# State-space stage of a Mamba and mixture-of-experts block: the last residual gates in the next chunk, the delta sums a step earlier, an eighth C product on GpSimd

## The chip, the cores and the metric

The kernel runs on one NeuronCore of one Trainium2 chip. The metric is the device time of one execution in microseconds (us), the median of several. The engines are called by the names of the profile: PE (TensorE, with its weight loads as PEld), DVE (VectorE), ACT (ScalarE), POOL (GpSimd) and SP (SyncE, which here only issues transfers). Each runs its own program in order, and they wait for one another by semaphores.

## The reference

The input is x of shape (4, 256, 64, 64). The first half of the layer is the stage that is changed:

```python
x = x + mamba(_ln_c(x), ...)             # over 4 sequences of 4096 positions, 512 inner channels, 16 states
u, res = split(in_proj(xs)); u = silu(conv4(u) + conv_b)
dt, Bm, Cm = split(x_proj(u), [16, 32])
delta = softplus(dt_proj(dt) + dt_b);  deltaA = exp(delta * A);  deltaBu = delta * Bm * u
state = deltaA * state + deltaBu;  y = sum_n(state * Cm)
out = out_proj((y + u * D) * silu(res))
```

The second half normalizes the tokens, computes a graph attention over 1,048,576 edges that chooses two of four experts for each of 16,384 tokens, runs the experts and adds the result. The change does not touch it.

## The kernel before

The function `mamba` works on 32 chunks of 512 positions. A chunk's recurrence is 16 **steps** (`STEPS`): four blocks d of 128 channels by four groups of 4 states. A step holds four scans q (32 channels by 4 states on the 128 partitions, 512 positions), so a chunk has 64 scans, numbered e. For step s of a chunk:

- POOL makes the scans' input (`inputs`, L768: hb<-delta_du_by_state,b_by_state). It runs two steps ahead: input s+2 comes before what POOL does for step s. The ring `hb` has four buffers, so input s waits until the total of step s-4 has been read (`summed`).
- ACT makes the decay of each scan (`decay`, L1107: da<-..., one `Exp` into one of three PSUM banks, `DA_OF`), and after the last scan of a step copies its last column (`carries`, L1121: carry<-hb), at place q=2 of the step after it.
- DVE scans (L856).
- The product with C is made in place on hb: by DVE for the steps in `BY_VECTOR` (L839, from a PSUM tile c_spread that PE fills by L964; it stands between scans q=2 and q=3 of the next step) and by POOL for the others (`outputs`, L773, from c_by_state; it waits for `carried`).
- PE sums over the states (`total`, L982: psy<-hb,fold, 8 profiled matmuls). After each fourth step DVE gates (`gate`, L845), and ACT seeds psy with u*D (`seed`, L1115).

Laid over the steps of chunk i are the pieces of chunk i+1 that come ahead of its recurrence (`PRE`) and those of chunk i-1 that come behind (`POST`). Three tables place them: `PE_ORDER` (name, step, PSUM slot psg0 to psg2) for PE, `ACT_AT` (name: step, q) for ACT, and `VEC_MID`/`VEC_END` for DVE. A PE piece waits until the earlier piece in its slot has been read. PRE of one chunk: mean, centre, square, var, rstd, norm; u0 to u3; four conv pieces with `u_silu`; dbc, dt0 to dt3, each followed by softplus on ACT (`soft`, L1060 to L1065: Abs, Relu, Exp, Ln) and by a PE matmul that adds the logarithm to psg (`delta_sum`, L969), after which DVE makes delta*u (du, L833) and ACT copies delta (copy, L1071); res0 to res3 with `res_silu` (L1044, L1045: table load, two Silu, table load back). SP replicates delta and delta*u over the states with 16 transfers for each d.

`bodies` runs chunk -1 (PRE alone) and chunk 0, then a hardware loop of 15 turns with two chunks each (odd, then even), then chunk 31 and a last POST. The "seam" below is the place from step 15 of one chunk to step 1 of the next.

Of the kernel before, what the change touches and what calls it, by code (L numbers as in the profile page):

```python
# [6 lines left out]
ACT = mybir.ActivationFunctionType  # L7
# [72 lines left out]
def sort_edges(nc, edge_src, edge_dst, keys_dram, src_dram, dst_dram, placed_dram, repeats_dram, counts, leaf, bound, repeats, early, w, s_idx, idx_loaded, gather):  # L80
# [5 lines left out]
    with ExitStack() as ctx:  # L86
# [84 lines left out]
        with nc.Block() as block:  # L171
# [373 lines left out]
STEPS = DT * NG  # L545
# [4 lines left out]
LOG_EXP = "natural_log_exp_and_others"  # L550
# [8 lines left out]
PRE = ["mean", "var"] + [f"u{d}" for d in range(DT)] + [f"conv{d}" for d in range(DT)] + ["dbc"] \  # L559
    + [f"dt{d}" for d in range(DT)] + [f"res{d}" for d in range(DT)]  # L560
POST = ["out0", "out1", "mean2", "var2", "h"]
PE_ORDER = [("mean", 0, 0), ("var", 1, 1), ("out0", 1, 2), ("out1", 2, 0), ("u0", 3, 1), ("u1", 3, 2), ("mean2", 4, 0),
# [3 lines left out]
PE_STEP = {name: step for name, step, _ in PE_ORDER}  # L566
SLOT = {name: slot for name, _, slot in PE_ORDER}
BY_VECTOR = sorted([s for s in range(STEPS) if s % 2 == 1] + [8])
BY_GPSIMD = [s for s in range(STEPS) if s not in BY_VECTOR]
PE_SUM = {10: 0, 11: 1, 12: 2, 13: 3}  # L570

VEC_MID = {"centre": 1, "centre2": 5, "du0": 11, "du1": 12, "du2": 13, "du3": 14}
VEC_END = {"norm": 2, "norm2": 8}

ACT_AT = {"square": (2, 1), "rstd": (2, 3), "x2_0": (3, 3), "x2_1": (4, 2), "u_out0": (4, 3), "u_out1": (5, 0), "u_out2": (5, 3), "u_out3": (6, 1),
# [3 lines left out]
OF_POST = ("x2_0", "x2_1", "centre2", "norm2", "square2", "rstd2", "h_out")  # L579


def mamba(nc, x_dram, w, tables, bc_dram):


    with ExitStack() as ctx:
# [6 lines left out]
        u, sres = pair("u", [P, DT, T]), pair("sres", [P, DT, T])  # L592
# [17 lines left out]
        psg = [ctx.enter_context(nc.psum_tensor(f"psg{k}", [P, T], F32)) for k in range(3)]  # L610
# [6 lines left out]
        pre_full, post_full = sem("pre_psum_full"), sem("post_psum_full")  # L617
        centred, squared, rstd_made, normed = sem("centred"), sem("squared"), sem("rstd_made"), sem("normed")
        upre_made, u_made, res_made, dbc_out = sem("upre_made"), sem("u_made"), sem("res_made"), sem("dbc_out")
# [12 lines left out]
        class Body:  # L632


            def __init__(self, i, next_pair, par, scan=True, pre=True, post=True, before=()):

                self.i, self.next_pair, self.par, self.scan, self.pre, self.post = i, next_pair, par, scan, pre, post
                self.pair, self.nxt = next_pair - par, 1 - par
                self.order = [n for n, _, _ in PE_ORDER if (pre if n in PRE else post)]
                self.before = before  # L640

            def has(self, name):
                return self.post if name in OF_POST else self.pre

        whole = [n for n, _, _ in PE_ORDER]

# [10 lines left out]
        pre_at = lambda n, name: n * len(PRE) + PRE.index(name) + 1  # L657
# [3 lines left out]
        with nc.Block() as block:  # L661
# [130 lines left out]
            def _(dve):  # L792
# [42 lines left out]
                def outputs(k, s):  # L835

                    dve.wait_ge(carried, k * STEPS + (s + 1))
                    dve.wait_ge(cp_made, k * len(BY_VECTOR) + (BY_VECTOR.index(s) + 1))
                    v.tensor_tensor(hb[s % 4][:, :, :], hb[s % 4][:, :, :], cp[:, None, :].to_broadcast([P, QB, T]), ALU.mult).then_inc(products_v, 1)  # L839
# [19 lines left out]
                def run(b):  # L859
                    for s in range(STEPS):  # L860
# [11 lines left out]
                        if s == 0 and b.post:  # L872
                            outputs(b.i - 1, STEPS - 1)
                        elif s - 1 in BY_VECTOR and b.scan:
                            outputs(b.i, s - 1)
# [8 lines left out]
            def _(pe):  # L884
# [77 lines left out]
                def spread(b, s):  # L962

                    mm(cp[:, :], sel[LANES:2 * LANES, s % NG, :], bc[b.par][LANES:2 * LANES, :], start=True, stop=True).then_inc(cp_made, 1)  # L964

                def delta_sum(b, d):

                    pe.wait_ge(soft_made, b.i * 4 + (4 + d + 1))
                    mm(psg[SLOT[f"dt{d}"]][:, :], ident[:, :], sq[:, d % 2, :], start=False, stop=True, skip_group_check=True).then_inc(delta_made, 1)  # L969

                def total(b, s):

                    d, gr = divmod(s, NG)
                    i = b.i
                    if s in BY_VECTOR:
                        pe.wait_ge(products_v, i * len(BY_VECTOR) + (BY_VECTOR.index(s) + 1))
                    else:
                        pe.wait_ge(products_p, i * len(BY_GPSIMD) + (BY_GPSIMD.index(s) + 1))
                    if gr == 0:
                        pe.wait_ge(seeded, i * DT + (d + 1))  # L980
                    for q in range(QB):
                        last = mm(psy[LANES * q:LANES * (q + 1), :], fold[:, :], hb[s % 4][:, q, :], start=False, stop=(gr == NG - 1), skip_group_check=True)  # L982
                    last.then_inc(summed, 1)

                def run(b):
                    for s in range(STEPS):
                        if s in PE_SUM and b.pre:
                            delta_sum(b, PE_SUM[s])
                        for name in b.order:
                            if PE_STEP[name] == s:  # L990
                                use(b, name)
                        if b.scan and s == 0:
                            pe.wait_ge(dbc_out, b.i + 1)
                            if b.post:
                                pe.wait_ge(products_v, b.i * len(BY_VECTOR))
                            spread(b, BY_VECTOR[0])
                        if b.scan:
                            total(b, s)
                            if s in BY_VECTOR[:-1]:
                                spread(b, BY_VECTOR[BY_VECTOR.index(s) + 1])  # L1000
                bodies(pe, run)
# [2 lines left out]
            def _(act):  # L1004
                f = nc.scalar.activation
# [6 lines left out]
                def piece(b, name):  # L1012
                    i, n, l = b.i, b.i + 1, b.i - 1
# [12 lines left out]
                    elif name.startswith("u_out"):  # L1026
                        d = int(name[-1])
                        act.wait_ge(pre_full, pre_at(n, f"u{d}"))
                        f(upre[:, d, HALO:HALO + T], psg[SLOT[f"u{d}"]][:, :], ACT.Copy).then_inc(upre_made, 1)
                    elif name.startswith("u_silu"):  # L1030
# [5 lines left out]
                        nc.scalar.preload_act_table_set(LOG_EXP)  # L1036
                        if d == DT - 1:
                            f(upre[:, :, 0:HALO], upre[:, :, T:T + HALO], ACT.Copy, scale=keep[:, bass.ds(n + 1, 1)]).then_inc(upre_made, 1)
                    elif name.startswith("res_silu"):
                        for d in (int(name[-2]), int(name[-1])):  # L1040
                            act.wait_ge(pre_full, pre_at(n, f"res{d}"))
                            if b.post and d == 0:
                                act.wait_ge(post_full, post_at(l, "out1"))
                            f(sres[nxt][:, d, :], psg[SLOT[f"res{d}"]][:, :], ACT.Silu).then_inc(res_made, 1)  # L1044
                        nc.scalar.preload_act_table_set(LOG_EXP)  # L1045
                    elif name == "dbc_out":
                        act.wait_ge(pre_full, pre_at(n, "dbc"))
# [4 lines left out]
                    elif name.startswith("soft"):  # L1052
                        d = int(name[-1])
# [12 lines left out]
                    elif name.startswith("copy"):  # L1066
                        d = int(name[-1])
# [916 lines left out]
```

## Time and profile before

| | |
|---|---|
| time, median of 3 runs | 6622.98 us (6619.03 to 6625.79) |
| profiled execution: its time, its span | 6612.92 us, 6611.1 us |
| granted TensorE clock over the span | 0.849 |
| first scan to last scan of the state-space stage | 89.5 us to 3964.4 us |
| chunk from 2035.05 to 2157.94 us: DVE, POOL, PE, ACT busy | 105.2, 107.1, 102.6, 82.8 us of 122.9 |

The busy times of the four engines in a chunk lie close together, and none fills the chunk. POOL's figure holds 25 operations in this window and 24 in the next. Times in the rows are microseconds from the start of the span, those marked ns apart; in square brackets stands how long the engine sat idle ahead of an instruction, and whose work ended that.

### The profile page before, as it was taken

Reading aid. Unit: us, or ns where it says so; the run is one execution under the profiler, and the core shown is the slowest. Engines: PE = TensorE matmul, PEld = TensorE weight load, DVE = VectorE, ACT = ScalarE, POOL = GpSimd, SP = SyncE. Lnnn points to the kernel's source line nnn. Section 1 sums busy time; section 2 is a strip of 40 time slices with the busy share of each in tenths; the row PEclk is TensorE's granted clock in tenths of the full one; section 3 lists DMA queues with packets and bytes.
Section 4 is the critical chain, followed back from the end, with each engine's and each line's share of the span. In section 5 each row is a group of like instructions: output and inputs, shape, how many; then the busy total and the mean of one; then the engine's idle time right before and its main releaser. Section 6 shows DMA issues by size and latency. Waiting matters only on the chain. (4 is left out here: it accounts for less than half of the span.)

```text
span 6611.1 us, 62397 instructions
## 1 busy us (share of the span) xinstructions
PE 5530.4 (84%) x16500; PEld 2239.1 (34%) x16500; DVE 5067.8 (77%) x5317; ACT 3212.6 (49%) x5160; POOL 4362.3 (66%) x1714
## 2 busy tenths in 40 slices
PE   6888788788788888887887867998788978879896
PEld 2222222222222222222222213444566634434343
DVE  4888888888888888888888897998776644420788
ACT  5667667666666676666666651222100122222222
POOL 4888888888888888888888880000377777747000
PEclk8788787887887887887877868999789999989998
DMA  4434434344344444444344435111210122213398
GB/s 92 103 93 100 102 93 110 93 103 106 87 109 100 97 108 99 97 100 103 93 100 103 97 83 213 48 48 47 49 57 20 23 52 52 49 45 64 131 354 288
DMA packets 298311, 646.99 MB, mean 98 GB/s; under 512 B 123010, under 2 KB 137858, under 8 KB 292258
## 3 DMA queue, kind: packets, MB, share of 16 engines
q1 hardware_dynamic: 244034, 535.14, 31.8%
q10 hardware_dynamic: 20448, 76.56, 3.0%
q0 software_dynamic: 33536, 32.32, 2.5%
q14 instruction: 223, 1.83, 0.1%
q8 instruction: 70, 1.15, 0.1%
HBM read 240.27 MB, written 135.07 MB: 57 GB/s over the span
## 5 line engine op out<-in xcount | busy, mean ns | idle before, releaser
L856 DVE TENSOR_TENSOR_SCAN hb<-da,carry,hb 128x512 f32<-128x512 f32 x2048 | 2474.6, 1264 | 324.2 <-ACT da L1107 307.0
L768 POOL TENSOR_TENSOR hb<-delta_du_by_state,b_by_state 128x2048 f32<-128x2048 f32 x512 | 2309.9, 4532 | 180.6 <-PE psy L982 104.3
L1107 ACT ACTIVATE da<-delta_du_by_state,a_by_state 128x512 f32<-128x512 f32 x2048 | 1377.2, 685 | 621.0 <-DVE hb L856 602.2
L773 POOL TENSOR_TENSOR hb<-hb,c_by_state 128x2048 f32<-128x2048 f32 x224 | 1011.2, 4514 | 471.9 <-ACT carry L1121 471.9
L982 PE MATMUL psy<-hb,fold 128*32 128x512 f32 x4096 | 705.7, 768 | 634.8 <-DVE hb L839 554.2
L1177 POOL DMA_INDIRECT src_rows<-node_src,s_idx x512 | 550.6, 1075 | 858.5 <-DMA s_idx<-edge_src_sorted 702.8
L1233 ACT ACTIVATE e_hid<-e_up,b 128x512 f32<-128x512 f32 x512 | 350.8, 687 | 1528.5 <-PE e_up L1215 1528.4
L1215 PE MATMUL e_up<-e_xn,w 128*128 128x512 f32 x2048 | 1008.2, 619 | 57.8 <-DMA e_xn<-x_normed 40.0
L1224 PE MATMUL e_down<-e_hid,w 128*128 128x512 f32 x2048 | 966.8, 596 | 37.6 <-ACT e_hid L1233 37.6
L839 DVE TENSOR_TENSOR hb<-hb,c_spread 128x2048 f32<-128x2048 f32 x288 | 651.6, 2263 | 21.5 <-PE c_spread L964 21.1
L959 PE MATMUL psg<-xn,w_in 128*128 128x512 f32 x1024 | 574.0, 707 | 6.4 <-ACT delta_du L1071 3.7
L1215 PEld LDWEIGHTS e_up<-e_xn,w 128*128 128x128 f32 x2048 | 400.3, 200 | 525.8 <-issue 523.0
L1224 PEld LDWEIGHTS e_down<-e_hid,w 128*128 128x128 f32 x2048 | 386.9, 192 | 537.6 <-issue 491.5
L982 PEld LDWEIGHTS psy<-hb,fold 128*32 128x32 f32 x4096 | 90.1, 119 | 1123.9 <-DVE hb L839 742.9
L959 PE MATMUL psg<-upre,diag 128*128 128x512 f32 x1024 | 456.4, 598 | 0.0
L964 PE MATMUL c_spread<-dt_b_c,sel 32*128 32x512 f32 x576 | 434.2, 842 | 0.0
L1545 PE MATMUL ps_repeats<-high_hot,low_hot 128*128 128x128 bf16 x2688 | 337.5, 297 | 63.5 <-DVE high_hot L77 63.5
L77 DVE TENSOR_TENSOR low_hot<-repeat_low,values 128x2048 bf16<-128x2048 bf16 x168 | 205.6, 1224 | 238.3 <-PE ps_repeats L1545 238.0
L959 PEld LDWEIGHTS psg<-xn,w_in 128*128 128x128 f32 x1024 | 233.0, 234 | 364.4 <-issue 354.0
L1545 PEld LDWEIGHTS ps_repeats<-high_hot,low_hot 128*128 128x128 bf16 x2688 | 306.4, 117 | 130.1 <-DVE high_hot L77 87.4
L1869 POOL DMA_DIRECT2D out<-y_sum x32 | 17.1, 534 | 471.9 <-DVE y_sum L1902 471.9
L959 PEld LDWEIGHTS psg<-upre,diag 128*128 128x128 f32 x1024 | 188.6, 189 | 265.8 <-issue 265.8
(322 smaller groups left out, 6018.6 us busy)
## 6 DMA issues: line engine op xcount, KB each, us to landing
delta_du_by_state<-delta_du SPq DMA_DIRECT2D x2048, 128.0 KB, 2.4
early_expert_outputs<-e_y ACTq DMA_DIRECT2D x104, 512.0 KB, 2.6
y_in<-early_expert_outputs SPq DMA_DIRECT2D x26, 2048.0 KB, 18.7
b_by_state<-b_c_rows SPq DMA_DIRECT2D x128, 256.0 KB, 5.2
y_gates<-gates SPq DMA_DIRECT2D x32, 1024.0 KB, 13.1
x_in<-in_x SPq DMA_DIRECT2D x32, 512.0 KB, 3.6
c_by_state<-b_c_rows SPq DMA_DIRECT2D x128, 128.0 KB, 5.7
x<-in_x SPq DMA_DIRECT2D x32, 512.0 KB, 3.6
```

What stands on the lines that cost most here:

```text
L768: g.tensor_tensor(hb[s % 4][:, :, :], rep[d % 2][:, :, 1, :], bt[par][:, gr:gr + 1, :].to_broadcast([P, QB, T]), ALU.mult).then_inc(dbu_ma ...
L773: g.tensor_tensor(hb[s % 4][:, :, :], hb[s % 4][:, :, :], ct[par][:, gr // 2:gr // 2 + 1, :].to_broadcast([P, QB, T]), ALU.mult).then_inc( ...
L839: v.tensor_tensor(hb[s % 4][:, :, :], hb[s % 4][:, :, :], cp[:, None, :].to_broadcast([P, QB, T]), ALU.mult).then_inc(products_v, 1)
L856: v.tensor_tensor_scan(hb[s % 4][:, q, :], da[DA_OF[e]][:, :], hb[s % 4][:, q, :], carry[:, QB * d + q, gr:gr + 1], ALU.mult, ALU.add).the ...
L959: last = mm(out, a, x, start=(k == 0), stop=(k == len(terms) - 1))
L964: mm(cp[:, :], sel[LANES:2 * LANES, s % NG, :], bc[b.par][LANES:2 * LANES, :], start=True, stop=True).then_inc(cp_made, 1)
L982: last = mm(psy[LANES * q:LANES * (q + 1), :], fold[:, :], hb[s % 4][:, q, :], start=False, stop=(gr == NG - 1), skip_group_check=True)
L1107: f(da[DA_OF[e]][:, :], rep[d % 2][:, q, 0, :], ACT.Exp, scale=a_rep[:, QB * d + q, gr:gr + 1]).then_inc(da_made, 1)
L1177: self.nc.gpsimd.indirect_dma_start(self.rows[par][:, k, :], None, self.table, index).then_inc(self.gathered[par][k % 2], 16)
L1215: last = mm(self.ps_up[k % RING][:, :], self.w1[:, e, t, ft * P:(ft + 1) * P], self.xn[c % 2][:, t, :], start=(t == 0), stop=(t == CT - 1))
L1224: last = mm(self.ps_down[t][:, :], self.w2[:, q, t * P:(t + 1) * P], self.hid[q % RING][:, :], start=(ft == 0), stop=(ft == FT - 1))
L1545: mm = nc.tensor.matmul(ps_repeats[:, 0:NT], low_hot[b % 2][:, c // SIDE, :, c % SIDE], high_hot[b % 2][:, c // SIDE, :, c % SIDE], start= ...
```

## The change

The product with C of step 8 goes from DVE to POOL, so that each makes eight a chunk. The two last residual gates (`res_silu23`) are computed on ACT in step 2 of the chunk that uses them, not in step 15 of the chunk before; their PSUM slots stay full until then, and mean goes to slot 1. `delta_sum` of all four blocks and dt2 move up a step. The total of step 15 is issued by PE behind the next chunk's mean. The two conv silu pieces move to a later place in their steps.

```diff
-PE_ORDER = [("mean", 0, 0), ...
-            ("dbc", 7, 2), ("dt0", 8, 0), ("h", 8, 1), ("dt1", 8, 2), ("dt2", 10, 1), ("dt3", 11, 0), ("res0", 12, 2),
+PE_ORDER = [("mean", 0, 1), ...
+            ("dbc", 7, 2), ("dt0", 8, 0), ("h", 8, 1), ("dt1", 8, 2), ("dt2", 9, 1), ("dt3", 11, 0), ("res0", 12, 2),
-BY_VECTOR = sorted([s for s in range(STEPS) if s % 2 == 1] + [8])
+BY_VECTOR = [s for s in range(STEPS) if s % 2 == 1]
-PE_SUM = {10: 0, 11: 1, 12: 2, 13: 3}
+PE_SUM = {9: 0, 10: 1, 11: 2, 12: 3}
-          ... "u_silu01": (7, 1), "u_silu23": (8, 2), ... "copy3": (15, 0), "res_silu23": (15, 3)}
+          ... "u_silu01": (7, 3), "u_silu23": (8, 3), ... "copy3": (15, 0), "res_silu23": (2, 0)}
...
+                        if s == 0 and b.post:
+                            total(b.i - 1, STEPS - 1)
...
-                        if b.scan:
-                            total(b, s)
+                        if b.scan and s < STEPS - 1:
+                            total(b.i, s)
...
+                    elif name == "res_silu23":
+                        for d in (2, 3):
+                            act.wait_ge(pre_full, pre_at(i, f"res{d}"))
+                            f(sres[b.par][:, d, :], psg[SLOT[f"res{d}"]][:, :], ACT.Silu).then_inc(res_made, 1)
+                        nc.scalar.preload_act_table_set(LOG_EXP)
```

PE at the seam inside the loop, before: the residual pieces (psg0 and psg2 from xn), the totals of steps 14 (hb2) and 15 (hb3), then mean (psg0 from x_in1).

```order
L959 MATMUL psg0<-xn,w_in 128x512 x2
L959 MATMUL psg2<-xn,w_in 128x512 x2
L978 REGISTER_ALU
L982 MATMUL psy<-hb2,fold 32x512 x4
L976 REGISTER_ALU
L982 MATMUL psy<-hb3,fold 32x512 x4
L959 MATMUL psg0<-x_in1,mean_w 128x512 x2
```

The same place now:

```order
L961 MATMUL psg0<-xn,w_in 128x512 x2
L961 MATMUL psg2<-xn,w_in 128x512 x2
L979 REGISTER_ALU
L983 MATMUL psy<-hb2,fold 32x512 x4
L961 MATMUL psg1<-x_in1,mean_w 128x512 x2
L983 MATMUL psy<-hb3,fold 32x512 x4
```

Mean has moved ahead of the last total and into slot 1, since slots 0 and 2 still hold residual gates.

PE from the total of step 9 (hb1) on, before: the sums (psg from sq, ident) and the dt pieces (psg from dt_b_c1, w_dt).

```order
L982 MATMUL psy<-hb1,fold 32x512 x4
L964 MATMUL c_spread<-dt_b_c0,sel 128x512
L968 REGISTER_ALU
L969 MATMUL psg0<-sq,ident 128x512
L959 MATMUL psg1<-dt_b_c1,w_dt 128x512
L978 REGISTER_ALU
L982 MATMUL psy<-hb2,fold 32x512 x4
L968 REGISTER_ALU
L969 MATMUL psg2<-sq,ident 128x512
L959 MATMUL psg0<-dt_b_c1,w_dt 128x512
L976 REGISTER_ALU
```

The same stretch now:

```order
L971 MATMUL psg0<-sq,ident 128x512
L961 MATMUL psg1<-dt_b_c1,w_dt 128x512
L983 MATMUL psy<-hb1,fold 32x512 x4
L966 MATMUL c_spread<-dt_b_c0,sel 128x512
L970 REGISTER_ALU
L971 MATMUL psg2<-sq,ident 128x512
L979 REGISTER_ALU
L983 MATMUL psy<-hb2,fold 32x512 x4
L970 REGISTER_ALU
L971 MATMUL psg1<-sq,ident 128x512
L961 MATMUL psg0<-dt_b_c1,w_dt 128x512
```

The sum of block 0 and dt2 stand ahead of the total of step 9, and the sum of block 2 stands between the total of step 10 and dt3, where before it came behind dt3 and the total of step 11.

ACT in step 2, before: the seed of psy, then a decay (da) and the square of the centred input.

```order
L1115 ACTIVATE psy<-u1,skip 128x512
L1103 REGISTER_ALU
L1107 ACTIVATE da0<-delta_du_by_state0,a_by_state 128x512
L1016 REGISTER_ALU
L1018 REGISTER_ALU
L1019 ACTIVATE sq<-xn 128x1024
```

ACT in step 2 now, with the two moved gates (sres1 from psg0 and psg2) between two table loads:

```order
L1123 ACTIVATE psy<-u1,skip 128x512
L1051 ISA
L1052 ACT_TABLE_LOAD
L1052 ACTIVATE sres1<-psg0 128x512
L1051 REGISTER_ALU
L1052 ACTIVATE sres1<-psg2 128x512
L1053 ACT_TABLE_LOAD
L1111 REGISTER_ALU
L1115 ACTIVATE da0<-delta_du_by_state0,a_by_state 128x512
L1019 REGISTER_ALU
L1021 REGISTER_ALU
L1022 ACTIVATE sq<-xn 128x1024
```

The square that feeds var stands one decay behind them, and PE's out0, which takes slot 2, waits for them.

## Rows read from the trace of the kernel before

**Rows 1.** The page: the span, and each engine's busy time in it.

```profile
span 6611.1 us, 62397 instructions
PE 5530.4 (84%) x16500; PEld 2239.1 (34%) x16500; DVE 5067.8 (77%) x5317; ACT 3212.6 (49%) x5160; POOL 4362.3 (66%) x1714
```

**Rows 2.** One line's instructions (centre, once a chunk): durations, first and last start.

```profile
L816 DVE TENSOR_TENSOR xn<-x_in,psg x30: 1220/1222/1222, 216.2 to 3755.2; 128x1024 f32<-128x1024 f32 x30
```

**Rows 3.** Busy time in one chunk: window, length, engines, granted clock, DMA share, GB/s.

```profile
2035.05:2157.94 122.89, 102.62 (x286) 33.03 (x286) 105.20 (x86) 82.80 (x136) 107.06 (x25) 0.81 0.45 105
```

**Rows 4.** Groups of DVE, 30 chunks (222 to 3879 us): busy, mean ns, idle before.

```profile
L856 DVE TENSOR_TENSOR_SCAN hb<-da,carry,hb 128x512 f32<-128x512 f32 x1921 | 2321.7, 1264 | 301.8 <-ACT da L1107 285.1 <-POOL hb L768 16.8
L839 DVE TENSOR_TENSOR hb<-hb,c_spread 128x2048 f32<-128x2048 f32 x270 | 610.9, 2263 | 21.1 <-PE c_spread L964 21.1
L833 DVE TENSOR_TENSOR delta_du<-psg,u 128x512 f32<-128x512 f32 x120 | 81.5, 679 | 137.5 <-PE psg L969 89.5 <-DMA delta_du_by_state<-delta_du 47.9
...
L816 DVE TENSOR_TENSOR xn<-x_in,psg 128x1024 f32<-128x1024 f32 x29 | 35.4, 1221 | 24.4 <-PE psg L959 24.4
```

**Rows 5.** Groups of POOL in the same stretch.

```profile
L768 POOL TENSOR_TENSOR hb<-delta_du_by_state,b_by_state 128x2048 f32<-128x2048 f32 x481 | 2170.2, 4532 | 103.7 <-PE psy L982 103.6
L773 POOL TENSOR_TENSOR hb<-hb,c_by_state 128x2048 f32<-128x2048 f32 x210 | 948.1, 4515 | 452.5 <-ACT carry L1121 452.5
```

**Rows 6.** ACT in order of time at the seam between the chunks at 2035 and 2158.

```profile
2148.22 1.28 ACT L1044 ACT_TABLE_LOAD   x1
...
2154.41 0.60 ACT L1044 ACTIVATE sres<-psg 128x512 f32<-128x512 f32 x1 [2.15 <-PE psg L959]
2155.03 1.28 ACT L1045 ACT_TABLE_LOAD   x1
2157.21 1.91 ACT L1107 ACTIVATE da<-delta_du_by_state,a_by_state 128x512 f32<-128x512 f32 x3 [0.90 <-issue]
```

**Rows 7.** DVE in order of time at two seams, the second with the loop branch.

```profile
2035.05 3.63 DVE L856 TENSOR_TENSOR_SCAN hb<-da,carry,hb 128x512 f32<-128x512 f32 x3 [4.28 <-ACT da L1107]
...
2145.04 4.78 DVE L856 TENSOR_TENSOR_SCAN hb<-da,carry,hb 128x512 f32<-128x512 f32 x4
2157.94 2.46 DVE L856 TENSOR_TENSOR_SCAN hb<-da,carry,hb 128x512 f32<-128x512 f32 x2 [8.11 <-ACT da L1107]
```

**Rows 8.** POOL in order of time, parts of the chunk from 2035.

```profile
2091.24 13.54 POOL L768 TENSOR_TENSOR hb<-delta_du_by_state,b_by_state 128x2048 f32<-128x2048 f32 x3
...
2130.77 4.51 POOL L773 TENSOR_TENSOR hb<-hb,c_by_state 128x2048 f32<-128x2048 f32 x1 [3.03 <-ACT carry L1121]
```

**Rows 9.** PE in order of time, parts of the same chunk.

```profile
2047.75 1.93 PE L982 MATMUL psy<-hb,fold 128*32 128x512 f32 x8 [1.18 <-POOL hb L773]
2049.73 2.68 PE L959 MATMUL psg<-sq,mean_w 128*128 128x512 f32 x4
...
2094.41 1.07 PE L982 MATMUL psy<-hb,fold 128*32 128x512 f32 x8
...
2119.88 1.94 PE L982 MATMUL psy<-hb,fold 128*32 128x512 f32 x8
...
2123.75 1.12 PE L959 MATMUL psg<-dt_b_c,w_dt 32*128 32x512 f32 x2 [0.35 <-ACT delta_du L1071]
...
2147.85 6.52 PE L959 MATMUL psg<-xn,w_in 128*128 128x512 f32 x8
```

**Rows 10.** Everything that touches hb, 222 to 3879 us: ns min/median/max.

```profile
L856 DVE TENSOR_TENSOR_SCAN hb<-da,carry,hb x1921: 1254/1259/1285, 220.9 to 3878.6; 128x512 f32<-128x512 f32 x193
...
L773 POOL TENSOR_TENSOR hb<-hb,c_by_state x210: 4497/4513/4566, 227.9 to 3873.3; 128x2048 f32<-128x2048 f32 x105
```

**Rows 11.** ACT in order of time: softplus of block 3, the carry of step 12, a square.

```profile
2048.64 1.04 ACT L1019 ACTIVATE sq<-xn 128x1024 f32<-128x1024 f32 x1
...
2125.02 0.67 ACT L1060 ACTIVATE sq<-psg,dt_b 128x512 f32<-128x512 f32 x1
...
2130.31 0.29 ACT L1121 ACTIVATE carry<-hb,keep 128x4 f32<-128x4 f32 x1
```

More of the change, by code:

```diff
@@ L561 @@
 POST = ["out0", "out1", "mean2", "var2", "h"]
-PE_ORDER = [("mean", 0, 0), ("var", 1, 1), ("out0", 1, 2), ("out1", 2, 0), ("u0", 3, 1), ("u1", 3, 2), ("mean2", 4, 0),
+PE_ORDER = [("mean", 0, 1), ("var", 1, 1), ("out0", 1, 2), ("out1", 2, 0), ("u0", 3, 1), ("u1", 3, 2), ("mean2", 4, 0),
             ("u2", 4, 1), ("u3", 4, 2), ("conv0", 5, 0), ("conv1", 5, 1), ("conv2", 6, 2), ("conv3", 6, 0), ("var2", 6, 1),
[1 row of a table removed]
[1 row of a table added]
             ("res1", 13, 1), ("res2", 14, 0), ("res3", 14, 2)]
@@ L642, in has @@
             def has(self, name):
+                if name == "res_silu23":
+                    return self.scan
                 return self.post if name in OF_POST else self.pre
@@ L969, in delta_sum, with total @@
                     mm(psg[SLOT[f"dt{d}"]][:, :], ident[:, :], sq[:, d % 2, :], start=False, stop=True, skip_group_check=True).then_inc(delta_made, 1)
-                def total(b, s):
+                def total(i, s):
                     d, gr = divmod(s, NG)
-                    i = b.i
                     if s in BY_VECTOR:
@@ L1038, in piece @@
                             f(upre[:, :, 0:HALO], upre[:, :, T:T + HALO], ACT.Copy, scale=keep[:, bass.ds(n + 1, 1)]).then_inc(upre_made, 1)
-                    elif name.startswith("res_silu"):
-                        for d in (int(name[-2]), int(name[-1])):
+                    elif name == "res_silu01":
+                        for d in (0, 1):
                             act.wait_ge(pre_full, pre_at(n, f"res{d}"))
```

4 rows, old and new, of the table ACT_AT are left out of this document.

## Prediction

> **What bounds the kernel now.** I first read the page: a span of 6611.1 us against 6612.92 us for the profiled execution, 10 us under the median of 6622.98. DVE is busiest after PE over the whole [rows 1], but only the state-space stage is changed, so the rest is read there. The centring of DVE comes once a chunk, and its first and last of 30 starts give a chunk of (3755.2 - 216.2)/29 = 122.0 us [rows 2]. In one chunk DVE works 105.2 us, PE 102.6 and ACT 82.8 [rows 3]; POOL makes 16 inputs and 7 products, 16 x 4.53 + 7 x 4.51 = 104.1 us [rows 5]. No engine fills the chunk. Two of them pass it to each other: scan, carry, C product, total, next input in the same buffer, next scan.
>
> Then I read who ends their waits. In four groups DVE idles 485 us in 30 chunks, 16.2 a chunk [rows 4]: 302 us ahead of scans, nearly all for ACT's decays, 137.5 ahead of du (4.6 a chunk) for the delta sums, 24 (0.8) ahead of the centring, 21 (0.7) for c_spread. POOL idles 556 us, 18.5 a chunk, of which 452 for a carry [rows 5]: it waits because DVE is late. The largest single wait is at the seam. ACT loads the Silu table at 2148.22, gets its second residual gate from PE only at 2154.41, loads the table back and makes the next decay at 2157.21 [rows 6]; DVE, whose last scan ended at 2149.8, stands for 8.11 us [rows 7]. That seam holds the loop's branch; at the one before, without it, DVE stands for 4.28 us [rows 7]. The mean of the two is 6.2 us a chunk.
>
> **The change part by part.**
>
> The C product of step 8 leaves DVE: 2.26 us less [rows 4]. The c_spread that it used leaves PE as well, and the 0.7 us for the next c_spread with it, since the tile is now free a step earlier. DVE's work becomes 102.9 us. POOL gets 4.51 us more [rows 5]: 108.7 of busy time, or 108.2 as its operations follow each other (three take 13.54 us from end to end, so 4.51 each, 24 of them) [rows 8]. That is the floor of the chunk, the lower end for everything that follows.
>
> The gates leave step 15: the seam wait of 6.2 us goes, and what is late next is the loop's branch. In the row the last ACT instruction ahead of the branch starts its issue at 2154.41 and the next after it starts at 2157.21, 2.8 us apart, with a table load of 1.28 between [rows 6]. DVE's own branch is covered today by its 8.11 us wait. I charge it the same 2.8 us from the start of its last scan (1.2 us long), so 1.6 us a turn of two chunks; the bounds are 0 and 2.8. Here the Trainium skill, "Runtime: NRT & Kernel Launch", section "Instruction fetch mechanics", says that a taken branch whose target lies outside the fetched window stalls for a fetch. The trace agrees: 0.90 us of ACT's wait is put down to issue at this place [rows 6].
>
> Their new place, step 2, costs ACT two table loads and two Silu, 2 x 1.28 + 2 x 0.60 = 3.8 us, ahead of the square. Var can start only after two scans and DVE's gate (3.0 us), ACT's seed and a decay (0.64 each, as three decays take 1.91), the 3.8 and the square (1.04) [rows 6, 11]: with a tenth for the handings over, 9.2 us after the first scan of step 1 begins. The total of step 15 no longer holds mean back, so the 0.8 us ahead of the centring goes.
>
> The sums go a step up. Sum 0 and sum 2 stood behind totals of steps 9 and 11, which wait for DVE's own C product in the following step. Now they come before it, and the 4.6 us of du go, and an estimated 0.9 with them: one of the smaller waits for a decay, behind softplus 2, whose four parts on ACT are held up by dt2 (a part of the 285 us of [rows 4]). But sum 2 and dt3 now stand behind the total of step 10, which waits for POOL.
>
> Taken off DVE together: 2.3 + 0.7 + 6.2 + 0.8 + 4.6 + 0.9 = 15.5 us, which would give a chunk of 106.5. That is below POOL's 108.2, so DVE's gains alone cannot be the answer; the chunk has to be followed along POOL and PE.
>
> I start at POOL's input 2 and use V for the start of var on PE:
> 1. Input 2 and product 0, 9.0 us, then the total of step 0 on PE, 1.93 us [rows 9]: V comes at 11.0. The other way to V is the ACT chain above: 9.2 us after step 1's first scan, which starts 1.5 us after input 2 (last line below), so 10.7. After the loop branch it is 10.7 + 1.6 = 12.3. V is thus at 11.0 or 12.3.
> 2. From V PE has continuous work up to the total of step 6, which frees the buffer for input 10. PE starts var at 2049.73 and that total at 2094.41, done at 2095.5; the third of the three inputs from 2091.24 starts at 2095.7 [rows 8, 9]. So input 10 starts 46.0 us after V. PE did not wait in between in these rows apart from fractions. POOL alone would be there after 12 operations, at 54.0 us of the chunk, against 57.0 by PE: POOL gets a new wait of 3 us here.
> 3. Input 10, product 8 (the new one), inputs 11 and 12, product 10: 22.5 us.
> 4. Behind product 10 PE does total 10, sum 2, dt3; ACT does softplus 3, copy 1, decays and the carry of step 12; then product 12. Before, the same chain went from 2119.88 (total 10) over 2125.02 (softplus 3) to 2130.77 (product 12) [rows 8, 9, 11], 10.9 us, of which about 0.6 was ACT waiting for scans: 10.3. POOL fills 9.0 of it with inputs 13 and 14.
> 5. Product 12, inputs 15 and 16, product 14, input 17: 22.5 us, and the next chunk's input 2 follows. DVE's step 14 ends 1.15 us ahead of product 14, and 11.6 us of scans and a C product later it is at step 1: 1.5 us after input 2, as used above.
>
> Sum: 11.0 + 46.0 + 22.5 + 10.3 + 22.5 = 112.3 us, and 113.6 behind a branch; mean 113.0. DVE fills 102.9 of this. It will idle in the rest: behind the conv gates, where ACT is away for some 4 us while its decays lead by three scans, 3.5 us, and in step 5, where PE's out and mean pieces come later against the scans than today. I find 1 to 2 us of room for it, so it stays just off the path.
>
> Stage: thirty chunks by 122.0 - 113.0 = 9.0 us are 270 us. Chunk 0, with no pieces behind, loses its seam and du waits, about 8 us. The last chunk has 22 POOL operations, 99 us, and DVE's own work there is about as long (64 scans 1.2 us apart, eight products, an estimate of 97): nothing gained. Together 278 us: 6613 - 278 = 6335 for the profiled kind of execution, and 10 more for the median: **6345 us**.
>
> What lies elsewhere: SP's queue keeps its order, and delta's replicas for block 1 are issued behind the last decay of the chunk and needed some 5 us after they land (an estimate: 16 issues from the end of step 15 on, and input 4 comes four POOL operations into the next chunk), so no transfer gets on the path. The sums and dt2 that move up wait for softplus and h while PE has nothing else that is ready.
>
> **The rivals.**
>
> Rival 1, POOL back to back: the PE stretch in 2 and the chain in 4 are hidden, because PE's clock is up when it begins. The chunk is 108.2 us and the time 6623 - 30 x 13.8 - 8 = 6201. For it: POOL waits mostly for carries [rows 5], which come earlier. Against it: input 10 starts 0.2 us after total 6 today [rows 8, 9], so PE was already at the point of holding POOL.
>
> Rival 2, PE becomes the bound and is slow. Its granted clock in the chunk is 0.81 [rows 3], and eight psy matmuls take 1.94 us at 1.2 GHz where they take 1.07 at 2.4 GHz [rows 9]. The eight matmuls of res2 and res3 take 6.52 us there [rows 9]. PE now waits longer ahead of total 0 and behind total 10; if it comes back at 1.2 GHz and stays for one more stretch of some 10 us in V's 46 and in the chain of 4, that is 5 us a chunk: 118 us, 6623 - 30 x 4 - 8 = 6495. It decides as soon as the low clock falls into those two stretches.
>
> Rival 3, slower: the C product on POOL is not covered. POOL's idle time is not spare, it is the time of carries, and an added product then moves input 11, step 11 and everything behind it. If the scans come no earlier, each chunk is 4.51 us longer: 32 x 4.5 = 144 us, 6767. It decides if what DVE and ACT give back brings product 8's neighbours forward by less than 4.5 us. Against it: 15.5 us of waits and work are taken off the scans, 6.2 of it at one place with a plain cause. The same sign would come from a shared port: the product on POOL reads two SBUF tiles and would stop a scan. Scans take 1254 to 1285 ns over 1921 of them, whatever POOL does, and products on POOL 4497 to 4566 [rows 10]. The Trainium skill, "SBUF — State Buffer", section "SBUF: two separate sides", states an exclusive lock between DVE and GpSimd for the case of two SBUF inputs, in which the loser blocks; by it POOL's eighth product could hold back scans for up to its length. These rows show no such wait for a scan that reads its decay from PSUM.
>
> Rival 4, no change: the gates in step 2 hold var back so far that they cost what the seam gives. V would have to be at about 20 us of the chunk, 8 later than the ACT chain gives.
>
> **How the numbers follow.** My forecast (chunk of 111 to 115.5 us, 6285 to 6420) has a chance of 0.60. Rival 1 and what lies between has 0.12, rival 2 (6420 to 6560) 0.20, rival 3 0.05, rival 4 0.03. The unknown prices are the branch (0 to 2.8 us a turn, 21 us either way of what I took) and the clock in 2 and 4 (2 us a chunk each way, 60 us). The range leaves out most of rival 1 and the upper part of rival 2: 6265 to 6460. A measurement of this kernel tells a change of about 0.2%, 13 us, from none: faster 0.92, same 0.03, slower 0.05.
>
> **What would show it.** Right: centring at intervals of 113 us; DVE idle at the seam under 2 us, more every second time; du waits near zero; POOL busy over 95% of the chunk, its remaining waits ahead of input 10 (for PE's psy) and product 12 (for a carry); DVE waits for ACT's decays in steps 5, 7 and 8. Wrong: a wait of DVE for POOL's input in most steps and no POOL wait (rival 1); PE psy ending POOL's waits at many steps with a granted clock below 0.8 (rival 2); product 8 delaying input 11 with DVE idle behind it as long as before (rival 3).

## The result, and the profile after

The changed kernel takes 6423.12 us in the median (6417.57 to 6428.23) against 6624.2: a ratio of 0.9702, 95% interval 0.9689 to 0.9715 (the two medians alone divide to 0.9696). The forecast was 6345 with a range of 6265 to 6460. The sign, the range and the places of the waits that had been worked out hold; the gain is 201 us where 278 were forecast. By the number alone, 6423 lies 3 us outside the forecast's own band of 6285 to 6420 and in the one given to rival 2; that the range takes it in is owed to the room left for that rival, whose mechanism is not what the time was lost to.

Centring, once a chunk, in the changed kernel (it answers to [rows 2]):

```profile
L818 DVE TENSOR_TENSOR xn<-x_in,psg x30: 1204/1210/1215, 204.8 to 3566.9; 128x1024 f32<-128x1024 f32 x30
```

(3566.9 - 204.8)/29 = 115.9 us a chunk, not 122.0 and not 113.0. The groups of DVE and POOL over 30 chunks (they answer to [rows 4, 5]):

```profile
L858 DVE TENSOR_TENSOR_SCAN hb<-da,carry,hb 128x512 f32<-128x512 f32 x1929 | 2342.5, 1265 | 321.0 <-ACT da L1115 319.6
L841 DVE TENSOR_TENSOR hb<-hb,c_spread 128x2048 f32<-128x2048 f32 x242 | 547.2, 2261 | 0.0
...
L835 DVE TENSOR_TENSOR delta_du<-psg,u 128x512 f32<-128x512 f32 x120 | 80.2, 669 | 0.0
```

```profile
L770 POOL TENSOR_TENSOR hb<-delta_du_by_state,b_by_state 128x2048 f32<-128x2048 f32 x484 | 2184.5, 4532 | 98.7 <-PE psy L983 98.7
L775 POOL TENSOR_TENSOR hb<-hb,c_by_state 128x2048 f32<-128x2048 f32 x241 | 1089.1, 4519 | 142.6 <-ACT carry L1129 142.4
```

The du and c_spread waits are gone to the last tenth, and POOL waits 241 us where it waited 556. But DVE's scans wait no less for ACT's decays than before, 321 us against 302. POOL in the even chunk from 1932 us:

```profile
1995.31 4.53 POOL L770 TENSOR_TENSOR hb<-delta_du_by_state,b_by_state 128x2048 f32<-128x2048 f32 x1 [3.14 <-PE psy L983]
...
2029.18 4.52 POOL L775 TENSOR_TENSOR hb<-hb,c_by_state 128x2048 f32<-128x2048 f32 x1 [2.46 <-ACT carry L1129]
```

These are the two waits forecast: 3 us ahead of input 10, and 1.3 (here 2.5) ahead of product 12. What was not forecast stands at the seam with the loop branch. ACT and DVE there:

```profile
2043.07 0.69 ACT L1115 ACTIVATE da<-delta_du_by_state,a_by_state 128x512 f32<-128x512 f32 x1 [1.16 <-DVE hb L858]
2048.18 1.91 ACT L1115 ACTIVATE da<-delta_du_by_state,a_by_state 128x512 f32<-128x512 f32 x3 [4.42 <-issue]
```

```profile
2048.91 3.63 DVE L858 TENSOR_TENSOR_SCAN hb<-da,carry,hb 128x512 f32<-128x512 f32 x3 [3.52 <-ACT da L1115]
```

ACT's last decay of the chunk and the first of the next start 5.1 us apart, with nothing in between but the branch, and DVE stands for 3.52 us. At the other seam ACT does not wait for issue. The 15 turns of the loop take the branch back 14 times, and ACT's wait for issue stands in the trace 14 times, 4.4 to 4.8 us each.

What ACT's sequencer did in these 5.1 us: the branch, the first instruction of the next turn, and the one behind it.

```profile
L653 ACTq COMPARE_BRANCH  x1: 45/45/45, 2043.1 to 2043.1; - x1
L653 ACTq FUSED_REGOPS  x1: 68/68/68, 2045.7 to 2045.7; - x1
...
L1114 ACTq FUSED_REGOPS  x1: 37/37/37, 2048.1 to 2048.1; - x1
```

There are two pauses, 2.6 and 2.4 us, with one short instruction between them. In the kernel before, the branch at 2154.5 was followed by one pause only: the next turn's first instruction came at 2157.0 and the second 0.1 us later. The prediction's 2.8 us holds that whole pause; the second one is new.

The chunk in the five terms of the prediction's sum, from one input 2 of POOL to the next, means over 13 and 14 chunks of the changed kernel:

| us | forecast | even chunks | chunks behind the branch |
|---|---|---|---|
| input 2 to V | 11.0; behind a branch 12.3 | 10.9 | 13.6 |
| V to input 10 | 46.0 | 46.3 | 47.9 |
| input 10 to the end of product 10 | 22.5 | 22.5 | 22.5 |
| to product 12 | 10.3 | 11.4 | 10.2 |
| product 12 to the next input 2 | 22.5 | 22.4 | 24.4 |
| sum | 112.3; 113.6 | 113.5 | 118.6 |

### The profile page after: what moved, and what is told of

Its sections match the earlier page's. It is cut to its first block and busy times, and to the rows that moved or that the text cites. A ratio compares the mean times of both kernels' runs of the same rounds, so it can differ in the third digit from the quotient of the medians.

```text
span 6418.4 us, 62072 instructions
## 1 busy us (share of the span) xinstructions
PE 5406.3 (84%) x16436; PEld 2207.4 (34%) x16436; DVE 5004.5 (78%) x5285; ACT 3183.9 (50%) x5160; POOL 4500.9 (70%) x1746
## 5 line engine op out<-in xcount | busy, mean ns | idle before, releaser
L858 DVE TENSOR_TENSOR_SCAN hb<-da,carry,hb 128x512 f32<-128x512 f32 x2048 | 2486.4, 1265 | 345.0 <-ACT da L1115 329.3
L775 POOL TENSOR_TENSOR hb<-hb,c_by_state 128x2048 f32<-128x2048 f32 x256 | 1156.8, 4519 | 145.3 <-ACT carry L1129 145.0
L983 PE MATMUL psy<-hb,fold 128*32 128x512 f32 x4096 | 687.3, 750 | 555.7 <-POOL hb L775 420.7
L961 PE MATMUL psg<-xn,w_in 128*128 128x512 f32 x1024 | 589.6, 723 | 26.5 <-ACT delta_du L1079 23.8
L841 DVE TENSOR_TENSOR hb<-hb,c_spread 128x2048 f32<-128x2048 f32 x256 | 578.9, 2261 | 0.4 <-ACT carry L1129 0.4
L966 PE MATMUL c_spread<-dt_b_c,sel 32*128 32x512 f32 x512 | 341.3, 751 | 0.0
```

The source lines that it names most:

```text
L775: g.tensor_tensor(hb[s % 4][:, :, :], hb[s % 4][:, :, :], ct[par][:, gr // 2:gr // 2 + 1, :].to_broadcast([P, QB, T]), ALU.mult).then_inc( ...
L858: v.tensor_tensor_scan(hb[s % 4][:, q, :], da[DA_OF[e]][:, :], hb[s % 4][:, q, :], carry[:, QB * d + q, gr:gr + 1], ALU.mult, ALU.add).the ...
L961: last = mm(out, a, x, start=(k == 0), stop=(k == len(terms) - 1))
```

## The experiments

All ratios are to the kernel before, run again on the chip of that experiment. Its medians there go from 6615.9 to 6624.2 us, so a difference in microseconds between two kernels from different groups of runs is uncertain by some 8 us. "Unrolled" is the changed kernel with its loop written out.

**The branch.**

```diff
-            with eng.Fori(0, (CHUNKS - 2) // 2) as j:
+            for j in range((CHUNKS - 2) // 2):
                 run(Body(j * 2 + 1, j + 1, 1, before=whole))
                 run(Body(j * 2 + 2, j + 1, 0, before=whole))
```

> The changed kernel with its loop of 15 turns written out, so that no engine takes a branch at a seam; nothing else differs. Theory A (the branch was mis-sized: chunks that start behind it last 118.6 us, the others 113.5, and the difference is the branch's whole): all chunks last 113.5, 15 x 5.1 = 76 us less, about 6347 us. Rival B (the branch costs what the prediction charged, 1.6 us a turn, and the rest of the difference is a two-chunk rhythm of POOL, PE and DVE): 20 to 25 us less, about 6400. Rival C (instructions that stream from memory without a loop cost as much as the branch): no change, 6423.

Measured 6329.89 us, ratio 0.9566 (0.955 to 0.9582), 93 us less than the changed kernel: theory A, and more than it asked (by the two ratios, 90 us). The same seam of the unrolled kernel on DVE, its centring, and its scans over 30 chunks:

```profile
1994.43 9.51 DVE L858 TENSOR_TENSOR_SCAN hb<-da,carry,hb 128x512 f32<-128x512 f32 x8
...
L818 DVE TENSOR_TENSOR xn<-x_in,psg x30: 1206/1211/1218, 204.3 to 3477.0; 128x1024 f32<-128x1024 f32 x30
...
L858 DVE TENSOR_TENSOR_SCAN hb<-da,carry,hb 128x512 f32<-128x512 f32 x1929 | 2341.4, 1266 | 235.6 <-ACT da L1115 235.5
```

Eight scans follow without a gap over the seam, and the scans wait 85 us less. The chunk is 112.8 us; the chain of the prediction gave 112.3 for a chunk without a branch. Against it the changed kernel loses 81 us in the 14 chunks behind a branch and 9 in the other 16.

> The changed kernel with six chunks in a turn of the loop: 5 turns where it has 15. If the cost lies with each branch, as the unrolled kernel suggests (93 us for 15), the time is 6330 + 5 x 6 = 6360 us, and one chunk in six is some 5 us longer than the others. If it lies elsewhere in the rolled form (register arithmetic in each chunk), it stays near 6420.

```diff
-            with eng.Fori(0, (CHUNKS - 2) // 2) as j:
-                run(Body(j * 2 + 1, j + 1, 1, before=whole))
-                run(Body(j * 2 + 2, j + 1, 0, before=whole))
+            with eng.Fori(0, (CHUNKS - 2) // 6) as j:
+                for k in range(3):
+                    run(Body(j * 6 + (2 * k + 1), j * 3 + (k + 1), 1, before=whole))
+                    run(Body(j * 6 + (2 * k + 2), j * 3 + (k + 1), 0, before=whole))
```

Measured 6376.72 us, 0.9639 (0.9623 to 0.9655), where 6360 was expected. Five turns take the branch back 4 times, and ACT waits 18.5 us for issue in four places, 4.4 to 5.0 us each. The cost grows with the branches but not in proportion: 4 of them cost 47 us against the unrolled kernel, the 10 that the changed kernel has more 46. The trace shows where: the four chunks behind a branch last 118.0 us on average and make up 20 of the 47; the other 26 last 113.8 against 112.8 and make up 24. So in this kernel half of the cost stands in chunks that do not follow a branch directly.

> The kernel before with its loop written out. Theory A (the branch is covered before by ACT's wait for res2 and res3, and lies open only since the gates left the seam): the chunks behind a branch are 1.4 us longer today, so at most 15 x 1.4 = 21 us less than before, ratio 0.997. Rival B (the branch costs some 5 us a turn wherever the gates are): 75 to 90 us less, ratio 0.987.

Measured 6614.68 us, 0.9994 (0.9984 to 1.0005): no change, so the branch cost the kernel before at most some 0.7 us a turn. It was not wholly hidden on ACT: its 14 pauses there, 2.4 to 3.4 us each, ran partly under the table load and left 17 us of idle time. In the trace of this run the first 15 chunks of the loop take 7 us less than in the kernel before and the last 15 take 12 us more; in the later ones DVE's wait at the seam (5.6 us) is for POOL's input and no longer for a decay. That fits a branch which lies beside a wait for another engine of about the same length; no run takes the two apart.

**One part undone, or done alone.**

> The changed kernel with the gates res2 and res3 computed in step 15 of the chunk before, as they were; the product, the sums, the total and mean stay as changed. Theory A (the seam wait was the main thing taken away, and the chunk is passed on over this seam): DVE's wait at the seam is again about 6 us instead of 1.7, and the chunk some 4.5 us longer: 6423 + 30 x 4.5 = about 6560 us. Rival B (the gates in step 2 hold back square, var and PE's long stretch by nearly what the seam gave): under 1 us a chunk, 6430 to 6450.

```diff
-          "res_silu23": (2, 0)}
+          "res_silu23": (15, 3)}
...
-                if name == "res_silu23":
-                    return self.scan
...
-                            act.wait_ge(pre_full, pre_at(i, f"res{d}"))
-                            f(sres[b.par][:, d, :], psg[SLOT[f"res{d}"]][:, :], ACT.Silu).then_inc(res_made, 1)
+                            act.wait_ge(pre_full, pre_at(n, f"res{d}"))
+                            f(sres[nxt][:, d, :], psg[SLOT[f"res{d}"]][:, :], ACT.Silu).then_inc(res_made, 1)
```

Measured 6483.63 us, 0.9794 (0.9777 to 0.981): 61 us slower than the changed kernel, near neither number. DVE's wait at the seam is back, 5.8 us and behind a branch 6.8:

```profile
2085.68 3.63 DVE L856 TENSOR_TENSOR_SCAN hb<-da,carry,hb 128x512 f32<-128x512 f32 x3 [6.77 <-ACT da L1113]
```

But the even chunks alone pay for it: they last 116.9 us against 113.5, and those behind a branch 118.6 as before. So of 4.5 us a chunk 2 come through, and a chunk behind a branch is 1.7 us longer than its neighbour, not 5.1. ACT's pause at the branch is a single one again, in all 14 places 2.6 to 3.3 us:

```profile
L651 ACTq COMPARE_BRANCH  x1: 45/45/45, 2082.1 to 2082.1; - x1
L651 ACTq FUSED_REGOPS  x1: 68/68/68, 2084.8 to 2084.8; - x1
...
L1112 ACTq FUSED_REGOPS  x1: 37/37/37, 2084.9 to 2084.9; - x1
```

The place of the two gates thus changes two things at the branch: whether a table load runs under the first pause, and whether there is a second pause. Why there is one is not shown. Moving the gates also changes what ACT's program holds ahead of the loop, and so where the loop lies in it; no run separates the two.

> The changed kernel with the delta sums and dt2 a step later, as they were; all else as changed. Theory A (the du waits of 4.6 us and a decay's 0.9 were on the path): they come back, and since steps 11 to 13 now wait 3.4 us for the decay behind softplus 3, part of which would go, the net is 2 to 4 us a chunk: 6490 to 6540 us. Rival B (those waits lay in time that DVE has to spare against POOL): within 15 us of 6423.

```diff
-  ("dt2", 9, 1)    PE_SUM = {9: 0, 10: 1, 11: 2, 12: 3}
+  ("dt2", 10, 1)   PE_SUM = {10: 0, 11: 1, 12: 2, 13: 3}
```

Measured 6475.47 us, 0.978 (0.9764 to 0.9797): 52 us slower, 1.7 a chunk, a little under theory A's range and far from B. The du waits return whole, and the scans wait 109 us less, 3.6 a chunk, since the waits in steps 13 (behind softplus 3) and 14 go:

```profile
L858 DVE TENSOR_TENSOR_SCAN hb<-da,carry,hb 128x512 f32<-128x512 f32 x1928 | 2343.9, 1266 | 211.8 <-ACT da L1115 211.7
...
L835 DVE TENSOR_TENSOR delta_du<-psg,u 128x512 f32<-128x512 f32 x120 | 82.2, 685 | 142.9 <-PE psg L971 77.6 <-DMA delta_du_by_state<-delta_du 62.7
```

> The kernel before with one line changed: the C product of step 8 goes to POOL. This is the prediction's rival 3 by itself. If POOL's product is not covered, up to 4.5 us a chunk more: 144 us slower, ratio 1.02. If DVE alone set the chunk, 2.3 us and the 0.7 us wait for c_spread less: 3.0 x 31 = 93 us faster, ratio 0.986. Theory A: POOL has 3.4 us of wait ahead of input 12 and 2.4 ahead of product 10 to take it, so DVE's gain comes in most part: ratio 0.987 to 0.992.

```diff
-BY_VECTOR = sorted([s for s in range(STEPS) if s % 2 == 1] + [8])
+BY_VECTOR = [s for s in range(STEPS) if s % 2 == 1]
```

Measured 6566.92 us, 0.9925 (0.9908 to 0.9942): faster by 0.75%, at the upper edge of what theory A gave, so rival 3 of the prediction is out. POOL covers the product; nearly all of its 104 us ahead of inputs is gone:

```profile
L768 POOL TENSOR_TENSOR hb<-delta_du_by_state,b_by_state 128x2048 f32<-128x2048 f32 x480 | 2164.9, 4530 | 6.6 <-PE psy L982 6.5
```

> The changed kernel with the C product of step 8 on DVE again, with its c_spread on PE; all else as changed. If POOL and the chain over it alone set the chunk, POOL's 4.5 us less make it shorter: down to 6423 - 30 x 4.5 = 6290 us. If DVE sets it, the 2.3 us product and the wait for c_spread make it up to 3 us longer: 6510. Theory A has both chains within 1 or 2 us of each other, so that neither effect comes whole: 6400 to 6470, with product 10 of POOL again waiting for a carry.

The reverse diff, on the changed kernel. Measured 6437.37 us, 0.9726 (0.9705 to 0.9747); the interval overlaps the changed kernel's, so the product's part in the rolled kernel is small or nothing. In the trace it is both in turn. From the twelfth chunk on two chunks take 232.1 us, exactly as in the changed kernel; in most of the earlier ones they take 235.5. The difference is TensorE's clock behind product 12 in the even chunks: where PE does total 12 and res1 at 1.2 GHz the chunk lasts 116.1 us, where it does them at 2.4 GHz 113.3. In the changed kernel it meets them at 2.4 GHz in the even chunks, and at 1.2 GHz in 13 of the 14 behind a branch (behind a wait of 4.1 us, not 0.7).

> The unrolled kernel with the C product of step 8 on DVE again. With the branches gone, DVE's and POOL's chains stand clear: by the waits ahead of inputs 10 and 12 POOL has room for the product, and DVE is 2.3 us a chunk fuller, so between 0.5 and 2.3 us a chunk more: 6345 to 6400 us. Rival: POOL's 4.5 us less shorten the chunk, below 6320.

The same on the unrolled kernel: 6413.15 us, 0.9695 (0.9674 to 0.9716), 83 us more, above the range expected. A chunk lasts 116.0 us against 112.8. DVE has 2.3 us more work and 36.6 us in 30 chunks, 1.2 each, of wait for c_spread; POOL, a product lighter, only waits longer (210 us ahead of its inputs). But here too the clock behind product 12 has changed: in the unrolled kernel PE does total 12 and res1 at 2.4 GHz in all 30 chunks, with the product back it does total 12 at 1.2 GHz in 29 of them. PE there, and the same two rows from a late even chunk of the rolled kernel with the product back:

```profile
2033.56 1.94 PE L983 MATMUL psy<-hb,fold 128*32 128x512 f32 x8 [4.01 <-POOL hb L775]
2035.43 3.78 PE L961 MATMUL psg<-xn,w_in 128*128 128x512 f32 x4
```

```profile
1823.12 1.06 PE L983 MATMUL psy<-hb,fold 128*32 128x512 f32 x8 [0.59 <-POOL hb L775]
1824.12 1.98 PE L961 MATMUL psg<-xn,w_in 128*128 128x512 f32 x4
```

The same twelve matmuls (a total and res1) take 5.7 us at 1.2 GHz behind a wait of 4.0 us, and 3.0 us at 2.4 GHz behind one of 0.6. ACT's gate res_silu01 waits for res1, and the decays behind it wait with the gate: DVE stands for 2.5 us in step 14, where the unrolled kernel has under 0.1. So the 3.2 us a chunk cannot be put down to DVE's work. In the rolled kernel the product costs nothing where the clock is up and some 3 us where it is down; whether a chunk without branches would do as well at full clock no run shows.

**The two waits of POOL, and the best version.**

> The unrolled kernel with var2 on PE behind the total of step 6, not ahead of it. POOL waits 2.8 us for that total ahead of input 10. Theory A (the chunk is passed over this wait): var2 takes 1.9 us on PE, so the wait falls to about 1 and the chunk from 112.9 to about 111: 6330 - 57 = 6273 us. Rival B (DVE's waits set the chunk and POOL's wait is the slack that they leave): the wait moves to product 12 and the time stays within 12 us of 6330.

```diff
-  ("conv3", 6, 0), ("var2", 6, 1), ("dbc", 7, 2)
+  ("conv3", 6, 0), ("var2", 7, 1), ("dbc", 7, 2)
```

Measured 6322.14 us, 0.9557 (0.954 to 0.9574).

> The unrolled kernel with the total of step 10 behind sum 2 and dt3 on PE, so that these two no longer wait for POOL's product 10. Theory A (POOL waits 2.2 us ahead of product 12 because softplus 3 and the carry of step 12 stand behind dt3, and dt3 behind that total): DVE's 3.7 us wait in step 13 and POOL's 2.2 us go, and the chunk falls to about 110.7: 6264 us. Rival B (input 14 now waits for the total instead, or product 12 waits for DVE's scans as such): under 0.7 us a chunk, 6310 to 6335.

```diff
+LATE_TOTAL = 10
...
-                        if b.scan and s < STEPS - 1:
+                        if b.scan and s == LATE_TOTAL + 1:
+                            total(b.i, s - 1)
+                        if b.scan and s < STEPS - 1 and s != LATE_TOTAL:
                             total(b.i, s)
```

Measured 6324.55 us, 0.9557 (0.954 to 0.9574). Both came out by their rivals B, and the 8 and 5 us that they gain lie within the intervals. The wait that was attacked fell (ahead of input 10 from 2.8 to 1.4 us; ahead of product 12 from 2.2 to 0), and others took its place, in the second kernel DVE's wait in step 14 (from under 0.1 to 2.4 us). That mean hides two kinds of chunk, which mostly alternate in that kernel (their lengths here and below go from one input 2 to the next). Where PE meets total 12 and res1 at 2.4 GHz the wait is 1.1 us and the chunk lasts 110.8, which is what theory A had worked out; where it meets them at 1.2 GHz the wait is 3.7 us and the chunk 114.4.

> The unrolled kernel with both moves on PE: var2 behind the total of step 6, the total of step 10 behind dt3. Alone they gave 8 and 5 us, each with its gain met by another wait. If the gate res_silu01 in step 14, which waits for res1 behind the total of step 12, now holds DVE by itself (2.4 us a chunk with the second move alone), the two together give no more than their sum, about 6315 us. If the chains were simply in each other's way, they give 1.5 to 2 us a chunk: about 6275.

Measured 6296.13 us, 0.9511 (0.9495 to 0.9528), with single times from 6283 to 6310: between the two expectations. In the profiled execution, the slowest of the four, 18 chunks last 110.8 to 111.1 us, with total 12 and res1 at 2.4 GHz, and 12 last 112.0 to 114.7, with total 12 at 1.2 GHz. That other executions have another mixture would explain the scatter; it is not shown, since only one was profiled.

> The same with res_silu01 one decay later, at (14, 3), so that DVE has its C product of step 13 and a scan more while ACT waits for res1. If that wait was what took the gains back, DVE's wait in step 14 falls by 1 us or more and the chunk to about 110.7: 6260 to 6275 us. If not, within 10 us of the kernel without this move.

```diff
-  "res_silu01": (14, 2)
+  "res_silu01": (14, 3)
```

Measured 6280.65 us, 0.95 (0.9484 to 0.9516). This is the best kernel, 142 us under the changed one (134 by the two ratios); the interval overlaps that of the kernel without the last move, so that move's own gain is not shown. DVE's wait is no longer in step 14, 1.1 us of it in step 15, and the low clock costs less: 11 chunks last 110.6 to 110.9 us at full clock, the other 19, with total 12 at 1.2 GHz, last 111.2 to 112.6. Two chunks of it, from one first scan to the next:

```profile
1865.65:1978.20 112.55, 93.34 (x284) 30.42 (x284) 103.27 (x85) 82.08 (x135) 109.24 (x25) 0.88 0.47 109
1978.20:2087.52 109.32, 93.93 (x284) 30.45 (x284) 103.15 (x86) 82.07 (x135) 106.50 (x25) 0.86 0.48 112
```

POOL is busy for 215.75 of these 221.87 us, 97%.

## Why the prediction was right or wrong, point by point

- **The floor and the way of reckoning.** That DVE's 15.5 us would not come whole, because the chunk must be followed along POOL and PE, held. In the even chunks four of the five terms came within 0.3 us, and the unrolled kernel's chunk, 112.8 us, within 0.5 of the sum for one without a branch.
- **Product 10 to product 12.** 9 + 1.3 us were forecast between the end of product 10 and product 12; the even chunks have 11.4. Total 10, sum 2 and dt3 ran at the low clock throughout in them. Worth 1 us in such a chunk; those behind a branch have 10.2. The wait of 3.4 us that DVE gets there in step 13 had been described as an order on PE, not priced as a DVE wait.
- **The branch: this step failed.** It was charged at 1.6 us a turn, with a bound of 2.8. Taking away all branches gives 93 us, 6.2 a turn, instead of 24; of the 77 us that the forecast was short, this is 69. Two things were wrong. The first is the size: 2.8 us was a right reading of ACT's pause in the kernel before, but it was carried over to a kernel in which a second pause of 2.4 us follows, so that DVE stands for 3.5 us. The second is the path: the charge was put on V alone and the other four terms were left as they are without a branch. Of the 5.0 us that a chunk behind a branch lasts over its 113.6, V holds 1.3, PE's stretch up to input 10 another 1.9, and the term behind product 12 another 1.9. In that last term PE does total 12 and res1 at 1.2 GHz behind a wait of 4.1 us, and DVE stands for 2.7 us in step 14. The one chunk behind a branch that lasts only 117.4 us is the one in which PE met them at 2.4 GHz.
- **DVE just off the path.** The runs neither confirm nor refute the room of 1 to 2 us. In the rolled kernel the product's return to DVE costs nothing once the clock behind product 12 is up; in the kernel without branches it costs 3.2 us a chunk, together with the low clock there. What holds in all of them is that 4.5 us less on POOL make nothing shorter, and that a wait taken from one engine turns up on the other, which the moves of var2 and total 10 show again.
- **The gates.** The wait of 6.2 us was the mean of two seams that differ by 3.8; over all seams of the kernel before it is 6.3, in a pattern of 4.3, 8.1, 7.2 and 5.6, and those with a branch wait only 1.2 us longer on average. The seam wait went in the even chunks and 3.5 us of it stayed behind the branch; the centring's wait went. V at 10.9 us in the even chunks shows that the block in step 2 did not hold the chain; it costs DVE 0.8 us. Undone, the move costs 61 us and not the 137 expected, because the chunks behind a branch last 118.6 us with the move and without it.
- **The product, and rival 3.** Covered by POOL as argued; alone it gives 0.75%. No scan is held up by the new products: scans take 1265 ns on average, before 1264.
- **The signs.** POOL was to be busy over 95% of the chunk; it is busy for 108 of 115.9 us, 93%, since the chunk is 3 us longer than forecast. DVE's waits were to stand in steps 5, 7 and 8; they stand above all in steps 2, 5, 8 and 13, and behind a branch at the seam and in step 14. Behind the conv gates they are 1.8 us, not 3.5.
- **Rival 1** did not come about: POOL waits 241 us in 30 chunks, 8 each. **Rival 2** in part: the low clock falls into the chain behind product 10 for 1 us in the even chunks, not 5, and it falls behind product 12, where no rival looked: 1.2 us in a chunk behind a branch, and up to 3.7 in the versions without one.

What stays open: why ACT pauses a second time behind the branch when the gates are in step 2, why with six chunks in a turn the chunks without a branch last 1 us longer than in the unrolled kernel, what decides the clock at which PE meets total 12, and how much of the best kernel's gain is its last move.

## What to carry to other kernels

When a wait goes, ask what it hid, on every engine's instruction stream too: here a loop branch that cost nothing measurable beside a wait for the gates cost 6 us a turn once that wait was gone, and writing the loop out then gave 93 us where it had given none before. Price a delay in every term of the chain behind it, not only in the one that it meets first, and look at the kinds of chunk and not only at their mean: here the same work takes 110.8 or 114.4 us by the clock at one place. In a ring of two engines that are busy for 91 and 96% of the period (DVE and POOL in the unrolled kernel), price a step for both: a moved wait is worth only what neither of them meets again within the same period. Undo parts one by one only against the full kernel and alone against the old: the three undone parts cost 61, 52 and 14 us (the last within its interval), and their sum of 127 is not the 201 gained.

## What the runs showed of the hardware that was not expected

A branch back to the loop's start leaves ACT without an instruction for 4.4 to 5.0 us where nothing else runs there, in two pauses of about 2.5 us with one short instruction between them. In the three kernels that have the gates in step 15 the same branch gives one pause, 2.4 to 3.4 us, partly under a table load. DVE's pause is 2.8 to 3.2 us in all of these; POOL's is 0.2 to 0.3 us with two chunks in a turn and 2.5 to 2.6 with six. Code written out for 30 chunks streams without any wait for issue on ACT, DVE or POOL inside the stage.

The twelve matmuls of total 12 and res1 took 3.0 us at 2.4 GHz and 5.7 at 1.2 GHz. Both kinds stand in one and the same kernel: with the product back on DVE in the rolled kernel, PE had stood for 0.6 us before the fast ones of its later even chunks and for 4.1 us before the slow ones of its earlier.
